# Projection tiles in parts with attention units between, and another order of sums and weight loads

### What is the reference?

```python
def reference(x, ...):
    # 16 heads of 64: softmax attention over all 4096 tokens
    h = ln(x)
    q, k, v = h @ Wq / 8, h @ Wk, h @ Wv          # per head
    x = x + concat_heads(softmax(q @ k.T) @ v) @ Wp + bp
    # two layers of shifted, windowed attention (8 heads, window 512) and gated FFN
    return x + two_layers(ln(x))

def _layer(x, wqkv, qs, ksc, wo, lg, lb, w1, b1, w2, b2):
    h = shift_token(x)                            # half the features come from the token before
    q, k, v = split(h @ wqkv)
    q, k = rotary_xpos(l2norm(q) * qs, l2norm(k) * ksc)
    x = x + local_attention(q, k, v) @ wo         # this window of 512 and the one before
    h = layernorm(shift_token(x)) * lg + lb
    a, g = split(h @ w1 + b1)                     # 2730 each
    return x + (a * gelu(g)) @ w2 + b2
```

### What does the change do?

The planner cuts pieces of the first two blocks: a query tile into four parts, a tile of the output projection or of q, k or v into two. A part is some of the tile's eight matmuls; all parts go to the same bank, only the last signals. Between parts of one tile no piece of either stream may come, only attention units. From the third slot on `split` is empty. The rotation's bank reads on VectorE come ahead of its first product, and the planner's model of the banks follows that. In the pass, the sums of the next stage come between the tiles 3 and 4 of a stage instead of ahead of all of them; variance, reciprocal root and normalisation of the next block move two to four tiles back accordingly; and the loads of the value weights wait until the second input block has landed.

```diff
+            self.split = {'qp': 4, 'wp': 2, 'q': 2, 'k': 2, 'v': 2}
         self.slot(None, None, 256)
         for a in range(17):
             if a == 1:
                 self.flush()
                 self.pairs = True
+                self.split = {}
...
+    def in_parts(self, pieces, n):
+        out = []
+        for e in pieces:
+            self.parts[e] = n.get(e[0], 1)
+            out += [('pre', e, i) for i in range(self.parts[e] - 1)] + [e]
+        return out
...
+    def pre(self, e):
+        _, e, i = e
+        if i == 0:
+            self.open(e, 0)
+            self.pe = max(self.pe, self.ready(e), min(self.bank))
+        self.pe += self.COST[e[0]] / self.parts[e]
+        self.order.append(('pre', e, i))
     def piece(self, e):
...
+            if kind == 'rot':
+                self.bank = [self.dve - 2.9, self.dve - 2.2]
...
-            elif A and not half and self.fits(A[0]):
-                opts.append((self.ready(A[0]), 0, A))
-            if B and not (B[0][0] == 'w2' and A) and self.fits(B[0]):
-                opts.append((self.ready(B[0]), 2, B))
+            elif A and not inB and (inA or self.fits(a0)):
+                opts.append((0 if inA else self.ready(a0), 0, A))
+            if B and not inA and not (B[0][0] == 'w2' and A) and (inB or self.fits(b0)):
+                opts.append((0 if inB else self.ready(b0), 2, B))
...
     def rot_v(self, v, own, e):
-        v.scalar_tensor_tensor(r0[:, :], self.qraw[:, cols], self.qs[l][:, :], self.TA1[:, :],
-                               op0=ALU.mult, op1=ALU.mult)
         v.wait_ge(self.s_f, self.f_count(e + (0,)))
         v.tensor_tensor(r1[:, :], self.f_bank(e + (0,))[:, :], self.TA2[:, :], op=ALU.mult).then_inc(self.s_fv, 1)
         v.wait_ge(self.s_f, self.f_count(e + (1,)))
         v.tensor_tensor(r2[:, :], self.f_bank(e + (1,))[:, :], self.TB2[:, :], op=ALU.mult).then_inc(self.s_fv, 1)
+        own.sig(v.scalar_tensor_tensor(r0[:, :], self.qraw[:, cols], self.qs[l][:, :], self.TA1[:, :],
+                                       op0=ALU.mult, op1=ALU.mult))
         v.wait_ge(self.s_fv, self.f_done(e + (0,)))
+        own.sync()
...
     def gpsimd_prog(self, g):
+            if dst is self.Wv:
+                g.wait_ge(self.s_x[1], 16)
...
     def proj_pe(self, pe):
         for s in range(8):
-            if s < 7:
-                self.stats_pe(pe, s + 1)
             pe.wait_ge(self.s_h0, s + 1)
             h = self.hP[s]
             for i, t in enumerate(self.tiles(s)):
+                if i == 4 and s < 7:
+                    self.stats_pe(pe, s + 1)
...
     def proj_v(self, v, own):
-                    if i == 0:
+                    if i == 4:
                         self.xvar_v(v, own, s + 1)
     def norms(self, i):
-        return {4: (0, 1), 6: (2, 3), 8: (4, 5), 10: (6,), 12: (7,)}.get(i, ())
+        return {6: (0, 1), 8: (2, 3), 10: (4, 5), 12: (6, 7)}.get(i, ())
     def proj_a(self, a):
-                if s < 7 and i == 3:
+                if s < 7 and i == 5:
                     self.xrstd_a(a, s + 1)
```

More of the change, by code:

```diff
@@ L161, in __init__ @@
         self.bank, self.done, self.expd, self.odone = [0.0, 0.0], {}, [], {}
-        self.opened, self.left = {}, []
+        self.opened, self.left, self.parts = {}, [], {}
         self.pairs = False
+        self.split = {'qp': 4, 'wp': 2, 'q': 2, 'k': 2, 'v': 2}
         self.slot(None, None, 256)
@@ L231, in fits, with open @@
         return not live or len(self.left) + len(new) - 1 - live[0] <= RING - 2
-    def open(self, e):
+    def open(self, e, n):
         for k in self.slots_of(e):
@@ L238, in open, with goes_on @@
                 self.left.append(self.USED[k[0]])
-            self.left[self.opened[key]] -= 1
+            self.left[self.opened[key]] -= n
+    def in_parts(self, pieces, n):
[4 more added lines that the diff above has]
+        return out
+    def goes_on(self, Q):
+        if not Q:
+            return False
+        e = Q[0]
+        return e[2] > 0 if e[0] == 'pre' else e[0] == 'w2' and e[4] == 1 or self.parts.get(e, 1) > 1
+    def pre(self, e):
[5 more added lines that the diff above has]
+        self.order.append(('pre', e, i))
     def piece(self, e):
         kind = e[0]
-        self.open(e)
+        self.open(e, 1)
         self.pe = max(self.pe, self.ready(e))
         if self.COST[kind]:
-            self.pe = max(self.pe, min(self.bank)) + self.COST[kind]
+            self.pe = max(self.pe, min(self.bank)) + self.COST[kind] / self.parts.get(e, 1)
         if self.DVE[kind] and not (kind == 'w2' and e[4] == 0):
@@ L328, in slot @@
             B = [('qp', s, t) for s in range(1, 8) for t in range(8)]
-        work = sum(self.COST.get(e[0], 0) for e in A + B)
+        A, B = self.in_parts(A, self.split), self.in_parts(B, self.split)
+        work = sum(self.COST.get(e[0], 0) for e in A + B if e[0] != 'pre')
         did, goal = 0.0, self.gnext + n
@@ L341, in slot @@
             opts = []
-            half = B and B[0][0] == 'w2' and B[0][4] == 1
-            if self.otrs and not half and self.ready(('otr', self.otrs[0])) <= self.pe:
+            inA, inB = self.goes_on(A), self.goes_on(B)
+            a0 = A[0][1] if A and A[0][0] == 'pre' else A[0] if A else None
+            b0 = B[0][1] if B and B[0][0] == 'pre' else B[0] if B else None
+            if self.otrs and not inA and not inB and self.ready(('otr', self.otrs[0])) <= self.pe:
                 self.piece(('otr', self.otrs.pop(0)))
@@ L369, in slot @@
                 e = Q.pop(0)
-                did += self.COST[e[0]]
-                self.piece(e)
+                if e[0] == 'pre':
+                    self.pre(e)
+                    e = e[1]
+                else:
+                    self.piece(e)
+                did += self.COST[e[0]] / self.parts.get(e, 1)
         assert not self.pend
@@ L401, in count @@
                     self.evac.append((eng, n[eng]))
-            for key in self.slots_of(e):
-                self.ring.setdefault((e[1],) + key, len(self.ring))
-                self.last[self.ring[(e[1],) + key]] = (at, len(self.evac))
+            piece = e[1] if e[0] == 'pre' else e
+            for key in self.slots_of(piece):
+                self.ring.setdefault((piece[1],) + key, len(self.ring))
+                self.last[self.ring[(piece[1],) + key]] = (at, len(self.evac))
             if e[0] in ('xst', 'zst'):
@@ L643, in tensor_prog @@
         for e in PLAN.order:
+            part, e = (e[2], e[1]) if e[0] == 'pre' else (PLAN.parts.get(e, 1) - 1, e)
             if e[0] == 'qk':
@@ L648, in tensor_prog @@
             elif e[0] == 'qp':
-                self.qp_pe(pe, e)
+                self.qp_pe(pe, e, part)
             elif e[0] == 'otr':
@@ L652, in tensor_prog @@
             elif e[0] == 'wp':
-                self.wp_pe(pe, e)
+                self.wp_pe(pe, e, part)
             elif e[0] in ('xst', 'zst'):
@@ L656, in tensor_prog @@
             elif e[0] in ('q', 'k', 'v'):
-                self.qkv_pe(pe, e)
+                self.qkv_pe(pe, e, part)
             elif e[0] == 'nrm':
@@ L671, in tensor_prog, with cut @@
                 self.w2_pe(pe, e)
+    def cut(self, e, part):
+        n = PLAN.parts.get(e, 1)
+        return range(part * 8 // n, (part + 1) * 8 // n), part == n - 1
     def wait_free(self, pe, key):
@@ L752, in av_pe, with qp_pe @@
                     x.then_inc(self.s_o, 1)
-    def qp_pe(self, pe, e):
+    def qp_pe(self, pe, e, part):
         _, s, t = e
-        self.wait_free(pe, e + (0,))
-        for c in range(NCH):
+        cs, last = self.cut(e, part)
+        if part == 0:
+            self.wait_free(pe, e + (0,))
+        for c in cs:
             x = pe.matmul(self.f_bank(e + (0,))[:, :], self.Wq[c][:, t * 128:(t + 1) * 128],
                           self.hP[s][:, c * 512:(c + 1) * 512], start=c == 0, stop=c == 7)
-        x.then_inc(self.s_f, 1)
+        if last:
+            x.then_inc(self.s_f, 1)
     def otr_pe(self, pe, e):
@@ L770, in otr_pe, with wp_pe @@
         x.then_inc(self.s_f, 1)
-    def wp_pe(self, pe, e):
+    def wp_pe(self, pe, e, part):
         _, w, oc = e
[L774 to L778, removed]
+        cs, last = self.cut(e, part)
+        slot = self.ring_slot(w, 'wp', oc // 2)[1]
+        if part == 0:
+            self.wait_ring(pe, w, 'wp', oc // 2)
+            if oc == 0:
+                pe.wait_ge(self.s_fv, self.f_done(('otr', 8 * w + 7, 0)))
+            self.wait_free(pe, e + (0,))
+        for kc in cs:
             c0 = (oc % 2) * 1024 + kc * 128
@@ L796, in stat_pe, with qkv_pe @@
             x.then_inc(self.s_f, 1)
-    def qkv_pe(self, pe, e):
+    def qkv_pe(self, pe, e, part):
         kind, w, l, i = e
-        if kind == 'q' and i == 0:
-            pe.wait_ge(self.s_h, PLAN.job(w, l) + 1)
-        self.wait_free(pe, e + (0,))
+        cs, last = self.cut(e, part)
         bank, hw = self.f_bank(e + (0,)), self.hw(w, l)
+        if part == 0:
```

(16 more changed lines are left out.)

### What did one profiled run look like?

The page is one execution under the profiler, slowest core; times in us unless marked ns, Lnnn a source line. Parts: engine busy times, 40 slices in busy tenths (PEclk is TensorE's granted clock), DMA queues, the critical chain, the costliest instruction groups (busy, mean ns, idle before and its releaser), DMA issues.

```text
span 5042.7 us, 104273 instructions; the slowest of 8 cores (5017.8 to 5042.7 us)
## 1 busy us (share of the span) xinstructions
PE 4555.1 (90%) x38304; PEld 2121.6 (42%) x38304; DVE 2236.2 (44%) x3965; ACT 2964.1 (59%) x3710; POOL 410.5 (8%) x864
## 2 busy tenths in 40 slices
PE   6789888899899999999999999999989999888898
PEld 2334444444344444444444444444444444333433
DVE  4432135054444445453534364553535353656453
ACT  2225888967576767576766767575767675304211
POOL 1000001010000001010101010010101010101100
PEclk9999998999999999999999999999999999999999
DMA  7665554466665453634443544534344635343355
GB/s 148 135 127 147 134 150 126 122 175 166 173 170 172 160 187 122 221 119 147 146 144 118 189 157 146 199 121 156 126 144 134 218 117 178 129 151 116 123 187 162
DMA packets 288022, 764.23 MB, mean 152 GB/s; under 512 B 33584, under 2 KB 82736, under 8 KB 286512
## 3 DMA queue, kind: packets, MB, share of 16 engines
q1 hardware_dynamic: 256368, 638.92, 40.0%
q0 software_dynamic: 31168, 118.64, 9.8%
HBM read 716.55 MB, written 137.49 MB: 169 GB/s over the span
## 4 chain that ended last, share of the span: by engine, by line
PE 65%; ACT 16%; issue 7%; DVE 5%; DMA 5%; SPq 1%; DVEq 0%; POOL 0%; ACTq 0%; POOLq 0%
PE pF L881 18%; PE pF L895 11%; ACT MP L1237 11%; PE pO L731 8%; PE pS L700 7%; PE pF L813 4%; PE pF L807 2%; DMA Pxsp<-xT 2%; PE pO L748 2%; PE pF L780 2%; PE pF L758 2%; PE pF L794 2%; PE pS L712 1%; PE pS L1462 1%; ACT Mgel L1228 1%
## 5 line engine op out<-in xcount | busy, mean ns | idle before, releaser
L1237 ACT ACTIVATE MP<-pS 128x1024 bf16<-128x1024 f32 x2048 | 1958.0, 1043 | 965.1 <-PE pS L702 961.2
L881 PE MATMUL pF<-Mhw,Mwr 128*128 128x512 bf16 x5632 | 1319.8, 385 | 37.7 <-DVE Mgel L1162 15.6
L700 PE MATMUL pS<-MQ,MKT 64*128 64x512 bf16 x2048 | 689.6, 384 | 156.7 <-ACT MP L1237 137.5
L881 PEld LDWEIGHTS pF<-Mhw,Mwr 128*128 128x128 bf16 x5632 | 526.0, 99 | 642.5 <-issue 97.4
L731 PEld LDWEIGHTS pO<-MV,MP 128*128 128x128 bf16 x16384 | 573.9, 98 | 403.8 <-issue 402.7
L731 PE MATMUL pO<-MV,MP 128*128 128x65 bf16 x16384 | 728.7, 195 | 1.5 <-ACT MP L1237 1.0
L702 PE MATMUL pS<-MQ,MKT 64*128 64x512 bf16 x2048 | 697.2, 388 | 0.0
L895 PE MATMUL pF<-Mu,Mwr 128*128 128x512 bf16 x2816 | 639.7, 379 | 5.5 <-DVE Mu L1168 4.9
L1168 DVE SCALAR_TENSOR_TENSOR Mu<-pF,b1t,Mgel 128x512 bf16<-128x512 f32 x352 | 262.6, 750 | 354.2 <-PE pF L881 353.7
L1162 DVE COPY Mgel<-pF 128x512 f32<-128x512 f32 x352 | 242.8, 690 | 344.4 <-PE pF L881 339.9
L700 PEld LDWEIGHTS pS<-MQ,MKT 64*128 64x128 bf16 x2048 | 148.0, 94 | 568.3 <-issue 548.8
(11 more groups left out here) (130 smaller groups left out, 4162.5 us busy)
## 6 DMA issues: line engine op xcount, KB each, us to landing
Mwr<-wsc SPq DMA_DIRECT2D x512, 512.0 KB, 4.3
Mwr<-wsc SPq DMA_DIRECT2D x256, 352.0 KB, 3.9
MV<-vd SPq DMA_DIRECT2D x128, 520.0 KB, 5.9
MKT<-ktd SPq DMA_DIRECT2D x128, 512.0 KB, 4.2
wsc<-wall POOLq DMA_DIRECT2D x64, 512.0 KB, 7.6
zs<-Mz POOLq DMA_DIRECT2D x128, 256.0 KB, 2.7
Mxr<-zs SPq DMA_DIRECT2D x128, 256.0 KB, 5.4
Pxsp<-xT SPq DMA_DIRECT2D x8, 2048.0 KB, 14.4
```

The source lines that it names most:

```text
L700: pe.matmul(S[:, 0:512], K[0:64, i * 128:(i + 1) * 128], Q[0:64, hh * 512:(hh + 1) * 512], start=True, stop=True, tile_position=(0, 0))
L881: x = pe.matmul(self.f_bank(e + (0,))[:, :], slot[:, c0:c0 + 128], hw[:, c * 512:(c + 1) * 512], start=c == 0, stop=c == 7)
L1237: a.activation(P[:, :], S[:, :], AF.Exp, scale=0.125).then_inc(self.s_exp, 1)
```

### How long did it take before?

| what | before |
|---|---|
| median of 3 runs | 5045.94 us (5042.71 to 5047.78) |
| profiled execution, its own time | 5044.23 us |
| profiled execution, span of the slowest core | 5042.7 us |
| spans of the 8 cores | 5017.8 to 5042.7 us |
| mean granted TensorE clock of the cores | 0.960 to 0.963 of full speed |
| TensorE matmuls busy | 4555.1 us (90%) |
| ScalarE busy | 2964.1 us (59%) |
| VectorE busy | 2236.2 us (44%) |
| chain that ended last | TensorE 65%, ScalarE 16%, issue 7%, VectorE 5%, DMA 5% |
| TensorE, 100 to 200 us (in the pass) | 74.94 of 100 us |
| TensorE, 500 to 550 us (first attention block) | 50.00 of 50 us |
| ScalarE, 500 to 550 us | 31.39 of 50 us |
| TensorE, 600 to 650 us (same block, later) | 40.71 of 50 us |
| ScalarE, 600 to 650 us | 50.00 of 50 us |

### Faster or slower?

New time over old: 0.9773, so faster.

The changed kernel took 0.9773 of the time before (95% interval 0.9748 to 0.9799): the two runs that count came at 4950.91 and 4922.25 us against a median of 5046.86 us over four runs, and 5046.86 x 0.9773 is 4932 us, some 115 us less. (Runs in which one die ran at a lower clock are left out of all comparisons; some kernels have few others.)

A forecast was written before the change was run, and what follows sets the result against it. It took three different things to bound the first fifth of the span, all serial with the rest; gains of 25 (pass), 40 and 13 (attention blocks) and 4 us (rotation) sum to 82: 5046 to 4964 us, range 4930 to 5002.

The forecast's parts named there:

- the 78 forecast for them: Gains forecast for pass and parts: 25 us in the pass, 40 in the first attention block, 13 in the second.
- The pass: Projection stages before attention: four tiles ahead of the sums shrink TensorE's later waits for VectorE's cast; 25 of 57 us gained.
- The first attention block: First attention block: query tiles in quarters fill ScalarE's gaps all along and the block becomes TensorE-bound; 40 us gained.
- put at 263 us: First attention block: TensorE's own work, 56 x 1.82 + 256 x 0.63 us, more than the exponentials' 233 us.
- The second attention block: Second attention block: with tiles in halves, two units fit per half and ScalarE idles less; 13 us gained.
- the 32 us lost: Second attention block: units at 37 instead of 55 in 50 us lose 16 us in each of two stretches.
- the earlier bank release in the rotation touches all sixteen jobs: Rotation, in all sixteen jobs: VectorE gives its banks back earlier; 4 us gained.
- The other side: All 64 rotations: first product 0.75 us later, VectorE binding, early gain eaten by upset later blocks; 48 us added, slower 0.04.

### Why was the prediction right in sum and wrong in its parts?

The forecast was 4964 us, a gain of 82 us, with a range of 4930 to 5002 us. The measured ratio puts the time at 4932 us, a gain near 115 us: inside the range, at its lower edge. The main cause of the outcome has two halves, told here by stretches of the kernel (medians of the cores). The new order in the pass and the tiles cut into parts gave 66 us (33 + 27 + 6), close to the 78 forecast for them. The other 45 us lie behind the second attention block and came from the rotation's edits, to which the forecast gave 4: the planner's line on when a rotation's two banks come free gave over 60 us, and VectorE's new order cost some 20 of them. That the sum lies in the range is in part luck: pass and rotation gave 49 us more than forecast, the two blocks 20 less.

- **The pass: 25 us forecast, 33 measured.** The forecast let each later wait of the sums for the cast shrink by the 7 us of four tiles ahead of it. The mechanism was right: with the pass put back alone the first exponential came at 378 us and not at 343. The term was mis-sized in three ways. On core 4, and on the two cores that ran the pass at a lower clock, the seven later waits vanished whole, some 57 us of them, and on the other five all but 3 to 20 us. Against that, on every core a new wait of 16.2 us came in, which the forecast did not have: the first stage's tiles now wait for their normalisation. And it counted no clock: on core 4 the sums of a stage ran at 1.73 us for eight matmuls and no longer at 3.34, with the granted clock at 1.00 where it had been 0.50 after the wait. How much of the gain belongs to the later loads of the value weights was not tried by itself.
- **The first attention block: 40 us forecast, 27 measured.** That it would become bound by TensorE was right: units with their parts come at an even 47 in 50 us where they came at 32 and then 55, and without the parts the block took 305 us again. The step that was off is the block's TensorE time after the change, put at 263 us; the block measured 278. The forecast gave a unit of attention 0.63 us and a query tile 1.82. A unit with a part takes 1.11 us, and a part is a quarter of 1.73 us (half of the 3.45 us that sixteen matmuls take), so a unit takes 0.68 us, and 256 of them with 56 tiles 271 us (174 + 97; an estimate from these figures). The other 7 us were not traced.
- **The second attention block: 13 us forecast, 6 measured.** The step that failed is that half of the 32 us lost could be had back by two units per half tile. On core 0 the eight tiles of the output projection held 14 units in 24 us before and 28 in 33 us after: 14 units more, worth 13 us at ScalarE's pace of 55 in 50 us, for 9 us more time. That is some 4 us, on 8 of 20 tiles: TensorE was busy nearly all of that time before and after (23.8 of 23.8 us, 32.8 of 33.2), so each unit put in lengthened it. Later units were only moved: the first half of the block became 12 us shorter, the second 7 us longer.
- **The rotation: 4 us forecast, 45 measured.** The step that failed is "the earlier bank release in the rotation touches all sixteen jobs". That term put the gain on VectorE's instruction order and gave the planner's line no term. It is the other way round. With the line in place and VectorE's order as before, the stretch after the second block took 3981 us; with both as before 4042; with VectorE's order changed alone 4062; with both changed 3999. So the line gives 61 to 63 us, and VectorE's order costs 18 to 20. Before, the model entered one bank for a rotation, which takes two, so TensorE was given rotation after rotation and stood for up to 2.3 us ahead of matmuls that needed the other bank, with an FFN tile behind them. With the line, an FFN tile and two units come between two rotations where the trace was read, and the wait for the second rotation matmul's bank fell from 28.4 us to 2.5 on core 0.
- **The other side: VectorE's later first product could add 48 us.** The direction was right, the size is 18 to 20 us: ahead of its first bank read VectorE waits 20.6 us and not 9.5 on core 0 over the 48 rotations of that stretch, and the product that used to fill this time comes after it. How TensorE loses by that was not traced; the 20 us are clear of the noise, the 18 have no interval. The gain in TensorE's order covers it three times over.

About half of what the planner's line gave is clock and not waiting. On core 0, with VectorE's old order and up to the last exponential, the same 27524 matmuls took 27 us less busy time with the planner's line, at a granted clock of 0.99 where it was 0.97; its idle time fell by 23 us. With both edits put back, one stretch of two rotations in a row, 1245.2 to 1258.7 us, ran at a granted clock of 0.50, the lower of the clock's two levels, and the FFN tile at its end took 3.57 us for eight matmuls instead of 1.89. The clock had fallen just ahead of these rotations, after waits of 0.35, 0.28 and 1.08 us within 3 us; which waits make it fall is not shown.

That a matmul which waits holds up the matmuls behind it is what the Trainium skill says in "PSUM — Partial Sum Buffer", section "Engine vs sequencer instructions": matmuls start and complete in program order. The trace agrees: the FFN tile came 0.60 us after the last matmuls of the second rotation began at 1253.75, and none ahead of its wait of 2.07 us.

### What carries over to other kernels?

Where a build-time model sets the order on an engine that works in order, check each of its terms against the trace at the pieces with the most waits: one line that told it when two buffers really come free was worth more than either of the two reworks beside it. Tiles in four parts brought 27 us in a block, tiles in two parts 6, so the grain of the parts is to be measured too. And an independent instruction placed ahead of a wait runs while the engine would wait anyway: moving it behind the wait to give back a buffer earlier lost 18 to 20 us here.

### What was not expected of the hardware?

In the profiled run of the changed kernel cores 6 and 7 went through most of the pass at a granted clock of 0.81, between its usual levels, while TensorE was busy without a break. The windows of core 7 (length; busy TensorE, weight loads, VectorE, ScalarE, GpSimd; granted clock; DMA share; GB/s):

```profile
50.00:290.00 240.00, 240.00 (x917) 99.46 (x916) 123.50 (x176) 56.23 (x68) 9.40 (x12) 0.81 0.76 137
```

and of core 4, on the same die:

```profile
50.00:290.00 240.00, 236.84 (x1097) 106.64 (x1095) 143.43 (x207) 67.33 (x82) 11.07 (x14) 1.00 0.85 153
```

On core 6 sixteen matmuls took 4.20 us and on core 4 3.45, and the first exponential came at 368 us on core 6 and at 326 on core 4. The 33 us of the pass are a median over all eight cores; on the other six the first exponential came 29 to 55 us earlier than in the kernel before. Why these two cores ran lower was not tried.

The Trainium skill, in "TensorE: Matmul & The Clock Gate", Part 1, tells of a peak-current limiter at 13/16 of the full clock, 0.8125, for a whole die. The level agrees with the 0.81 here; that it takes the whole die does not show in this run, where core 4 was at 1.00 in the same stretch of its own span.
